# Runge-Kutta steps on one core: w0 summed by TensorE, and VectorE's operations regrouped

**Trace summary.** The page is one execution under the profiler, slowest core; times in us unless marked ns, Lnnn a source line. Parts: engine busy times, 40 slices in busy tenths (PEclk is TensorE's granted clock), DMA queues, the critical chain, the costliest instruction groups (busy, mean ns, idle before and its releaser), DMA issues.

```text
span 1983.3 us, 37692 instructions
## 1 busy us (share of the span) xinstructions
PE 1838.2 (93%) x14471; PEld 1372.2 (69%) x14471; DVE 1078.5 (54%) x2639; ACT 808.9 (41%) x1827; POOL 380.9 (19%) x301
## 2 busy tenths in 40 slices
PE   6999799899999999999999999999999995699888
PEld 6999676477567747765775677477667742488887
DVE  3444322453635554564545555454635545699998
ACT  2444343244334334333443443253334321266666
POOL 0266300140013004000400210040004004022222
PEclk9999799899999999999999999999999997799999
DMA  9225133031111301310311112022102000000000
GB/s 336 94 95 222 43 129 128 1 128 65 65 65 64 128 1 65 128 64 2 128 65 64 65 73 120 1 82 112 65 16 113 2 9 0 1 17 17 17 17 23
DMA packets 22577, 140.40 MB, mean 71 GB/s; under 512 B 1964, under 2 KB 9864, under 8 KB 17800
## 3 DMA queue, kind: packets, MB, share of 16 engines
q1 hardware_dynamic: 22408, 138.07, 17.8%
HBM read 120.90 MB, written 17.17 MB: 70 GB/s over the span
## 4 chain that ended last, share of the span: by engine, by line
issue 50%; PE 31%; DVE 9%; POOL 8%; DMA 1%; ACT 1%; SPq 0%; POOLq 0%; DVEq 0%; ACTq 0%
PE bank L741 7%; POOL rstd L552 7%; PE bank L690 4%; PE bank L680 4%; PE bank L792 3%; PE bank L981 3%; PE bank L974 3%; DVE arena L1520 3%; DVE arena L1532 1%; PE bank L785 1%; PE bank L814 1%; POOL arena L597 1%; PE bank L751 1%; POOL arena L572 1%; DMA arena<-in_L_cond_ada_w 1%
## 5 line engine op out<-in xcount | busy, mean ns | idle before, releaser
L1051 ACT ACTIVATE arena<-bank,col 128x512 f32<-128x512 f32 x448 | 306.8, 687 | 468.8 <-PE bank L741 312.7
L741 PE MATMUL bank<-xm_high,w_ring 128*128 128x512 f32 x1024 | 332.3, 400 | 4.0 <-DVE xm_low L1393 4.0
L552 POOL TENSOR_TENSOR rstd<-spread,minus_half 128x4 f32<-128x4 f32 x24 | 24.3, 1011 | 1111.1 <-DVE spread L1326 955.3
L792 PE MATMUL bank<-arena,w_out 128*128 128x512 f32 x512 | 228.2, 598 | 0.0
L741 PEld LDWEIGHTS bank<-xm_high,w_ring 128*128 128x128 f32 x1024 | 193.3, 189 | 47.2 <-DVE xm_low L1393 4.4
L741 PE MATMUL bank<-xm_low,w_ring 128*128 128x512 f32 x512 | 200.3, 391 | 0.0
L552 POOL TENSOR_TENSOR rstd<-ss,minus_half 128x32 f32<-128x32 f32 x32 | 172.8, 5427 | 109.4 <-DVE ss L1399 109.4
L1370 DVE STREAM_TRANSPOSE arena<-arena 32x512 f32<-32x512 f32 x256 | 179.9, 703 | 8.6
L792 PEld LDWEIGHTS bank<-arena,w_out 128*128 128x128 f32 x512 | 94.6, 190 | 114.3 <-issue 111.3
L741 PE MATMUL bank<-w_ring,xm_high 128*128 128x512 f32 x512 | 161.4, 396 | 0.0
L1051 ACT ACTIVATE arena<-bank 128x512 f32<-128x512 f32 x176 | 104.0, 595 | 125.4 <-PE bank L741 78.6
(11 more groups left out here) (138 smaller groups left out, 2883.2 us busy)
## 6 DMA issues: line engine op xcount, KB each, us to landing
w_ring<-w_parts SPq DMA_DIRECT2D x32, 3072.0 KB, 10.9
w_parts<-arena SPq DMA_DIRECT2D x24, 512.0 KB, 2.6
arena<-in_L_cond_qkv_w SPq DMA_DIRECT2D x12, 512.0 KB, 10.6
arena<-in_x SPq DMA_DIRECT2D x4, 1024.0 KB, 8.3
out_x<-arena SPq DMA_DIRECT2D x32, 128.0 KB, 1.7
w_out<-in_L_cond_out_w SPq DMA_DIRECT2D x1, 2048.0 KB, 18.5
w_f<-in_L_cond_ffn_w SPq DMA_DIRECT2D x2, 1024.0 KB, 15.5
arena<-in_L_cond_ada_w SPq DMA_DIRECT2D x1, 1536.0 KB, 14.3
```

Source lines behind the costliest of these rows:

```text
L552: pool.tensor_tensor(dst, src, minus_half[:, 0:n], ALU.pow).then_inc(dst_ready.sem, 1)
L741: last = mm(ps[:, :], narrow(c, n), wide(c, w), start=((c, n, w) == (0, 0, 0)), stop=((c, n, w) == last_pass))
L792: last = mm(y_bank[c][:, :], w_out[:, QUAD * q + h, c * P:(c + 1) * P], oT[:, h, :], start=(q == 0 and h == 0), stop=(q == QUADS - 1 and h ...
L1051: act.activation(dst, ps[:, 0:width], func, **kw).then_inc(ring.emptied_sem["act"], 1)
```

**Starting point.**

- time, median of 3 runs: 1985.91 us (1985.34 to 1987.93)
- the profiled execution's own time: 1985.07 us
- its span in the profile: 1983.3 us
- TensorE (PE) busy: 1838.2 us, 93% of the span
- VectorE (DVE) busy: 1078.5 us, 54%
- ScalarE (ACT) busy: 808.9 us, 41%
- GpSimd (POOL) busy: 380.9 us, 19%

**Reference program.**

```python
def _derivative(q, p, drive, coupling, bias):
    i_couple = jnp.tanh(q) @ coupling.T
    dq = q - q ** 3 / 3.0 - p + drive + i_couple + bias
    dp = EPSILON * (q + ALPHA - BETA * p)
    return (dq, dp)

def _rk4_step(q, p, drive, coupling, bias):
    dq1, dp1 = _derivative(q, p, drive, coupling, bias)
    dq2, dp2 = _derivative(q + 0.5 * DT * dq1, p + 0.5 * DT * dp1, drive, coupling, bias)
    dq3, dp3 = _derivative(q + 0.5 * DT * dq2, p + 0.5 * DT * dp2, drive, coupling, bias)
    dq4, dp4 = _derivative(q + DT * dq3, p + DT * dp3, drive, coupling, bias)
    q_next = q + DT / 6.0 * (dq1 + 2 * dq2 + 2 * dq3 + dq4)
    p_next = p + DT / 6.0 * (dp1 + 2 * dp2 + 2 * dp3 + dp4)
    q_next = jnp.clip(q_next, -CLAMP, CLAMP)
    p_next = jnp.clip(p_next, -CLAMP, CLAMP)
    return (q_next, p_next)
...
(_, _), q_trace_tbn = jax.lax.scan(scan_fn, (q0, p0), drive_tbn)
return jnp.swapaxes(q_trace_tbn, 0, 1)
...
x = x + _L0_cond_ref(cond_2048, x, ...)
x = x + _L1_cond_ref(x, cond_2048, ...)
x = x + _L2_cond_ref(x, cond_2048[:, None, :], ...)
x = x + _L3_cond_ref(cond_2048, cond_2048, x, ...)
```

**Modification.** TensorE now adds the drive and minus p into the first stage's banks, by the identity and by a new minus_ident, right after the fourth coupling of the step before; GpSimd's w0 is gone. ScalarE squares both halves in one operation of 256 and scales q0, q1 and q2 for p's sum, which GpSimd adds up in three operations that VectorE shared before. VectorE does a cube for both halves at once, keeps z's partial sums in a PSUM bank and puts other operations between dependent ones: the cubes between z's mixes, both raises ahead of both clips. The drive for the next step is made one half in the second stage and one in the third. The transposes that turn a finished step's output move from the start of the step to just ahead of the fourth coupling. The counts of the semaphores follow and are left out here.

```diff
@@ -313,12 +313,13 @@
         v_wide = view("v_wide", V_WIDE, H * T).rearrange("p (h n) -> p h n", h=H)
 
         q_of = [view(f"q{i}", 256 * i, 256).rearrange("p (c b) -> p c b", c=C) for i in range(4)]
-        names = ("drive0", "drive1", "tanh", "v", "p0", "p_raw", "w0", "y1", "y2", "z", "p_scaled", "q_scaled", "p_sum", "outT")
+        names = ("drive0", "drive1", "tanh", "v", "p0", "p_raw", "y1", "y2", "z", "p_scaled", "q_scaled0", "p_sum", "outT", "q_scaled1", "q_scaled2")
         net = {n: view(n, 1024 + 256 * k, 256).rearrange("p (c b) -> p c b", c=C) for k, n in enumerate(names)}
         drive_of = (net["drive0"], net["drive1"])
-        q0_ident, q1_ident = view("q0_ident", 7424, P), view("q1_ident", 7552, P)
+        q0_ident, q1_ident, minus_ident = view("q0_ident", 7424, P), view("q1_ident", 7552, P), view("minus_ident", 7680, P)
+        assert 1024 + 256 * len(names) <= 7424
         out_rows = view("out_rows", 8192, 256)
-        sq_bank, raw_bank = (bank[6], bank[7]), bank[5]
+        sq_bank, raw_bank, z_bank = bank[6], bank[5], bank[7]
 
         o2T = sb("o2T", [P, C, P])
         shift_col = sb("shift_col", [P, C])
@@ -591,32 +592,21 @@
                 xt = x_feat[:, :, bass.ds(t, 1), :].rearrange("p c t b -> p c (t b)")
                 pool.tensor_tensor(net["outT"], xt, q_of[0], ALU.add).then_inc(outT_ready.sem, 1)
 
-            def first_w(t, par):
-
-                pool.wait_ge(p_ready.sem, p_ready.at(t, 1))
-                pool.tensor_tensor(net["w0"], drive_of[par], net["p0"], ALU.subtract).then_inc(w0_ready.sem, 1)
-
-            def net_step(t, par, before, ahead):
-
-                pool.wait_ge(q_scaled_ready.sem, q_scaled_ready.at(t, 1))
-                pool.wait_ge(p_scaled_ready.sem, p_scaled_ready.at(t, 1))
-                pool.wait_ge(z_ready3.sem, z_ready3.at(t, 2))
-                pool.tensor_tensor(net["p_sum"], net["p_scaled"], net["q_scaled"], ALU.add).then_inc(p_sum_ready.sem, 1)
-
-                pool.wait_ge(z_ready3.sem, z_ready3.at(t, 4))
+            def net_step(t, before):
+
+                pool.wait_ge(z_ready3.sem, z_ready3.at(t, 1))
                 if before is not None:
                     sum_out(before)
-                if ahead is not None:
-                    pool.wait_ge(drive_ready.sem, drive_ready.at(ahead, C))
-                    first_w(ahead, 1 - par)
-
-            pool.wait_ge(drive_ready.sem, C)
-            first_w(0, 0)
-            net_step(0, 0, None, 1)
-            for i in range(T // 2 - 1):
-                net_step(2 * i + 1, 1, 2 * i, 2 * i + 2)
-                net_step(2 * i + 2, 0, 2 * i + 1, 2 * i + 3)
-            net_step(T - 1, 1, T - 2, None)
+                pool.wait_ge(p_scaled_ready.sem, p_scaled_ready.at(t, 1))
+                pool.wait_ge(q_scaled_ready.sem, q_scaled_ready.at(t, 1))
+                pool.tensor_tensor(net["p_sum"], net["p_scaled"], net["q_scaled0"], ALU.add).then_inc(p_sum_ready.sem, 1)
+                for k in (1, 2):
+                    pool.wait_ge(q_scaled_ready.sem, q_scaled_ready.at(t, k + 1))
+                    pool.wait_ge(p_sum_ready.sem, p_sum_ready.at(t, k))
+                    pool.tensor_tensor(net["p_sum"], net["p_sum"], net[f"q_scaled{k}"], ALU.add).then_inc(p_sum_ready.sem, 1)
+            net_step(0, None)
+            for t in range(1, T):
+                net_step(t, t - 1)
             pool.wait_ge(q_ready.sem, q_ready.at(T, C))
             pool.wait_ge(turned.sem, T - 1)
             sum_out(T - 1)
@@ -982,12 +972,16 @@
                         if k == C - 1:
                             last.then_inc(coupled.sem, 1)
 
-            def net_step(t, before):
+            def open_step(t):
+
+                pe.wait_ge(drive_ready.sem, drive_ready.at(t, C))
+                add_tile(bank[0:2], ident[:, :], drive_of[t % 2], True)
+                pe.wait_ge(p_ready.sem, p_ready.at(t, 1))
+                add_tile(bank[0:2], minus_ident, net["p0"], False)
+
+            def net_step(t):
                 even, odd = bank[0:2], bank[2:4]
-                if before is not None:
-                    turn_out(before)
-                pe.wait_ge(w0_ready.sem, w0_ready.at(t, 1))
-                add_tile(even, ident[:, :], net["w0"], True)
+
                 couple(t, 0, even)
                 pe.wait_ge(y1_ready.sem, y1_ready.at(t, 1))
                 add_tile(odd, ident[:, :], net["y1"], True)
@@ -999,16 +993,17 @@
                 couple(t, 2, even)
                 pe.wait_ge(z_ready3.sem, z_ready3.at(t, 4))
                 add_tile(odd, ident[:, :], net["z"], True)
+                if t > 0:
+                    turn_out(t - 1)
                 couple(t, 3, odd)
 
-            pe.wait_ge(consts3.sem, 2)
+            pe.wait_ge(consts3.sem, 3)
             pe.wait_ge(kept_in.sem, 16)
-            net_step(0, None)
-            net_step(1, None)
-            for i in range(T // 2 - 1):
-                net_step(2 * i + 2, 2 * i)
-                net_step(2 * i + 3, 2 * i + 1)
-            turn_out(T - 2)
+            open_step(0)
+            for t in range(T):
+                net_step(t)
+                if t + 1 < T:
+                    open_step(t + 1)
 
             pe.wait_ge(out_ready.sem, T - 1)
             turn_out(T - 1)
@@ -1181,12 +1176,8 @@
                 act.wait_ge(rows_free.sem, rows_free.at(t, 1))
                 act.activation(out_rows, bank[4][:, 0:D], ACT.Copy).then_inc(out_ready.sem, 1)
 
-            def drive(t, par):
-                if isinstance(t, int) and t == 0:
-                    act.wait_ge(shift_ready.sem, 1)
-                for c in range(C):
-                    act.activation(drive_of[par][:, c, :], x_feat[:, c, bass.ds(t, 1), :].rearrange("p t b -> p (t b)"), ACT.Identity,
-                                   bias=shift_col[:, c:c + 1]).then_inc(drive_ready.sem, 1)
+            def drive(t, par, c):
+                act.activation(drive_of[par][:, c, :], x_feat[:, c, t, :], ACT.Identity, bias=shift_col[:, c:c + 1]).then_inc(drive_ready.sem, 1)
 
             def scaled(t, src, dst, coef, ready, waited):
 
@@ -1198,20 +1189,22 @@
                     for c in range(C):
                         act.wait_ge(q_ready.sem, q_ready.at(t, C * i + c + 1))
                         act.activation(net["tanh"][:, c, :], q_of[i][:, c, :], ACT.Tanh).then_inc(tanh_ready.sem, 1)
-                    for c in range(C):
-                        act.activation(sq_bank[c][:, 0:B], q_of[i][:, c, :], ACT.Square, scale=(STEP[i] / 3) ** 0.5).then_inc(sq_ready3.sem, 1)
-                    if i == 0:
-                        scaled(t, q_of[0], "q_scaled", P_NEXT["q0"], q_scaled_ready, (q_ready.sem, q_ready.at(t, C)))
-                        if before is not None:
-                            send_out(before)
-                    if i == 1 and ahead is not None:
-                        drive(ahead, 1 - par)
+                    act.activation(sq_bank[:, 0:C * B], q_of[i].rearrange("p c b -> p (c b)"), ACT.Square, scale=(STEP[i] / 3) ** 0.5).then_inc(sq_ready3.sem, 1)
+                    if i < 3:
+                        scaled(t, q_of[i], f"q_scaled{i}", P_NEXT[f"q{i}"], q_scaled_ready, (q_ready.sem, q_ready.at(t, C * i + C)))
+                    if i == 0 and before is not None:
+                        send_out(before)
+                    if i in (1, 2) and ahead is not None:
+                        drive(ahead, 1 - par, i - 1)
                     if i == 3 and ahead is not None:
                         scaled(ahead, net["p0"], "p_scaled", P_NEXT["p0"], p_scaled_ready, (p_ready.sem, p_ready.at(ahead, 1)))
 
             act.activation(q0_ident, ident[:, :], ACT.Copy, scale=EXTRA[1]["q0"]).then_inc(consts3.sem, 1)
             act.activation(q1_ident, ident[:, :], ACT.Copy, scale=EXTRA[2]["q1"]).then_inc(consts3.sem, 1)
-            drive(0, 0)
+            act.activation(minus_ident, ident[:, :], ACT.Copy, scale=EXTRA[0]["p0"]).then_inc(consts3.sem, 1)
+            act.wait_ge(shift_ready.sem, 1)
+            for c in range(C):
+                drive(0, 0, c)
             scaled(0, net["p0"], "p_scaled", P_NEXT["p0"], p_scaled_ready, (p_ready.sem, 1))
             net_step(0, 0, None, 1)
             net_step(1, 1, None, 2)
@@ -1519,79 +1512,68 @@
 
                 dve.scalar_tensor_tensor(dst, src, coef, other, ALU.mult, ALU.add).then_inc(done.sem, 1)
 
-            def cubed(t, i, c):
-
-                dve.wait_ge(sq_ready3.sem, sq_ready3.at(t, C * i + c + 1))
-                dve.scalar_tensor_tensor(net["v"][:, c, :], sq_bank[c][:, 0:B], -OWN[i], q_of[i][:, c, :], ALU.add, ALU.mult).then_inc(v_ready.sem, 1)
-
-            def raised(t, i, c):
-
-                dve.wait_ge(v_ready.sem, v_ready.at(t, C * i + c + 1))
-                dve.wait_ge(coupled.sem, coupled.at(t, C * i + c + 1))
-                dst = q_of[i + 1][:, c, :] if i < 3 else raw_bank[:, c * B:(c + 1) * B]
```

(71 more changed lines are left out.)

**Predicted.** No engine alone, but a loop of coupling, raise and tanh, closed last by w0's side branch, was taken to bound each step; 7.87 us becomes 7.68, 0.19 less, 6 us over 32 steps: 1985.9 to 1980 us, range 1971 to 1987.

**After the run.** Run time stayed within half a per cent, down by 0.46%.

The changed kernel takes 1978.05 us (median of 5 runs, 1976.61 to 1979.28) for 1985.91 us: the ratio is 0.9954, with a 95% interval of 0.9943 to 0.9965. It is faster by about 8 us.

What follows compares the result with a forecast made beforehand.

Steps and rivals of the forecast that it cites:

- its first step: At a step's end, the first coupling waits for GpSimd's w0 (drive minus p); the change removes that 0.34 us.
- the stretch from the fourth coupling to the next first one: At a step's end, from fourth to first coupling: falls from 2.53 to about 2.05 us.
- the rest: The step's other stages, 5.34 us together, become about 5.63 us.
- VectorE's shorter queue: VectorE loses two mixes, has half as many cubes and no longer delays the last raise: about 0.14 us more.
- no engine alone bounds the step: In the stretch of 32 steps, VectorE is busy 95% and TensorE 90%, so neither alone sets the 7.87 us.
- What was given back: Transposes ahead of the fourth coupling and z behind a cube cost 0.2 us; the first coupling's restart 0.1 us.
- the first coupling's restart: The first coupling, now waiting for its tanh rather than following an add, costs 0.1 us.
- The way in which it could have ended slower: GpSimd's three sums ahead of p and ScalarE's two added scalings cost 0.15 us net a step, about 1991 us; slower 0.14.

**Why the number was right and its first step was wrong.**

**The main cause of the gain.** A Runge-Kutta step fell from 7.87 to 7.62 us, 0.25 us in each of 32 steps, which makes the 8 us measured (1985.91 to 1978.05 us). It took both halves of the change. With TensorE's sum of drive and minus p put alone into the kernel before, the step stayed at 7.87 us (ratio 0.9996, 0.9986 to 1.0005); with VectorE's regrouping alone and GpSimd still making drive minus p, it was 7.88 us (ratio 0.9989, 0.9979 to 0.9998). Two paths ran side by side: the one from the clipped p over GpSimd to the first coupling, and VectorE's queue, which held the first raise. Whichever of the two was not shortened set the step, at 7.87 to 7.88 us: with TensorE's sum alone VectorE still went from the second stage's raise to the next step's first one without an idle gap in 6.15 us, and with the regrouping alone TensorE idled 0.82 us for GpSimd ahead of the first coupling, and VectorE 0.44 us for that coupling.

**The forecast's terms.** The prediction put the stretch from the fourth coupling to the next first one at 2.05 us, and it measured 2.05 us; it put the rest at 5.63 us (its terms, 5.34 and 0.3, make 5.64), and that measured 5.57 us; the step at 7.68 us, measured 7.62 us. The sum held: 1980 us forecast, 1978.05 us measured.

**The step that failed.** It read the wait of the first coupling for drive minus p as what closes the step last, worth 0.34 us by itself, and counted VectorE's shorter queue as a gain of 0.14 us beside it; from VectorE's 95% busy it took it that no engine alone bounds the step. With TensorE's sum alone the coupling did move forward by 0.34 us, to 2.19 us after the fourth, and the step gained nothing, since VectorE's 6.15 us from the second stage's raise to the next step's first one stayed. VectorE's one listed wait, 0.18 us a step, lies ahead of the second raise, outside that stretch, and is no room in it. An idle engine's wait (TensorE idled 0.61 us for GpSimd) showed what that engine waited for, not what the loop waited for. The sum came out right because the change also shortened VectorE's queue, and that is in part luck: by the same reading TensorE's sum alone would have gained most of the 8 us, and it gained nothing.

**What shortened VectorE's queue.** Not the two mixes that moved to GpSimd: given back to VectorE in the changed kernel, they left the step at 7.61 us, and VectorE took 5.81 us from the second raise to the next first one in place of 6.15 us. Three things in that stretch are still lighter there than in the kernel before. z's first mix has moved out of it, behind the first raise, into the time in which the tanh and the second coupling run: 0.33 us. Three cubes of 256 (0.34 us from a cube's start to the next operation's) stand in place of six halves (0.20 us each): 0.18 us. And both raises come ahead of both clips: before, a clip right behind the raise that it reads started 0.32 us after it, and behind a raise that it does not read it starts 0.20 us after; two clips make 0.24 us. By these starts that is about 0.75 us of work, an estimate; the stretch is only 0.34 us shorter, since VectorE now waits in it, for the square, the fourth coupling and, 0.16 us, the first coupling. The largest of the three is a matter of where an operation stands, and not of a dependence or of an operation saved. How much of the gain hangs on each was not run.

**What was given back.** The prediction charged 0.2 us to z, which waits behind a cube that needs the whole square, and to the transposes, and 0.1 us to the first coupling's restart. The restart is there: 1.89 us from the first to the second coupling in place of 1.79 us. For z it was the right place and nearly the right size: from the third to the fourth coupling, where z's add stands, it is 1.89 us in place of 1.67 us, 0.22 us more, and with z's mix put ahead of the cube it was 1.63 us. The step fell by less, to 7.49 us, since the last raise then waited for p's way over GpSimd; so the lateness cost 0.13 us net, and that run took 1972.48 us (ratio to the kernel before 0.9929, 0.9909 to 0.9949). What the forecast did not have is a gain of 0.09 us from the second to the third coupling (1.88 to 1.79 us); without it the rest of the step would have been 5.66 us. The transposes cost nothing of their own in that run: z's add and they lay within the time that the coupling waits for its tanh anyway. There back-to-back dependence was the better order: z's last mix then waits for the one before it (0.52 us from start to start in place of 0.33 us), in time that VectorE would have idled for the square.

**The way in which it could have ended slower.** The prediction feared GpSimd's three dependent sums ahead of p. VectorE does wait 0.42 us for them, but in the changed kernel the fourth coupling held the last raise by 0.1 us more than p did, so they didn't close the step. With z early they did, and moving the first of them forward then gave 0.04 us a step (7.49 to 7.45 us, from one trace of each).

**What to carry to other kernels.**

In a loop over several engines, a wait says who came last at that instruction, not what sets the period; follow each engine's queue once around the loop and look for a stretch without idle time before a wait is priced. Where two paths end within some tenths of a microsecond, each fix alone can measure as nothing (here 7.87 and 7.88 us a step, and 7.62 us with both), so they have to be tried together before either is dropped. Where an operation stands counts as well as whether it is there: behind the first raise z's first mix no longer lies on the stretch that closes the loop, though VectorE still does it. Putting independent work between dependent instructions pays only if that work is ready: a cube that waits for its square, placed ahead of a mix that TensorE needs, cost 0.13 us a step here.

**What the runs showed of the hardware that was not expected.**

A mix of two SBUF tiles on VectorE stretches while GpSimd sums SBUF tiles: with GpSimd's three sums put into the kernel before, one took 0.80 us in place of 0.42 us and ended 0.29 us after GpSimd's sum, and the step grew to 8.04 us although VectorE had two mixes less. With the two mixes given back in the changed kernel, another mix of two SBUF tiles started 0.55 us into a sum of GpSimd (1803.20 after 1802.65); it took 0.46 us and ended 0.28 us after the sum. In the changed kernel GpSimd makes the same three sums and VectorE's mixes of z, which have one operand in PSUM, kept 0.42 us (one at 1807.94 ran wholly within GpSimd's sum of 1807.70 to 1808.43):

```profile
L1513 DVE SCALAR_TENSOR_TENSOR bank<-arena,bank 128x256 f32<-128x256 f32 x56 | 23.5, 420 | 0.0
...
L1513 DVE SCALAR_TENSOR_TENSOR arena<-arena,bank 128x256 f32<-128x256 f32 x28 | 11.5, 411 | 0.0
```

These are its groups by form, from 1745 to 1955 us (count, busy us and mean ns of one). So z's bank in PSUM, which looked like a detail of the change, is a place where its mixes don't meet GpSimd's sums; that it is necessary wasn't tried alone.

The Trainium skill gives a reason, in "SBUF — State Buffer", section "SBUF: two separate sides": VectorE and GpSimd share a pair of ports under an exclusive lock, which a VectorE operation with two SBUF inputs wants against a GpSimd operation that reads SBUF, and whoever comes second is blocked until the first has finished. The trace agrees that the later one waits: the mix of 0.80 us started 0.22 us into GpSimd's sum (1812.85 after 1812.63) and ended 0.29 us after it. Why less than a mix's own 0.42 us is left behind the sum, no run here shows.
